# Attention scores in three PSUM banks in turn, with TensorE taking the next pair's scores ahead of the values

### What is the reference?

```python
q = (query @ Wq + bq).reshape(B, Nq, 16, 8).transpose(0, 2, 1, 3)
k = (key @ Wk + bk).reshape(B, Nk, 16, 8).transpose(0, 2, 1, 3)
v = (value @ Wv + bv).reshape(B, Nk, 16, 8).transpose(0, 2, 1, 3)
attn = softmax(einsum('bhqd,bhkd->bhqk', q, k) * SCALE)
out = einsum('bhqk,bhkd->bhqd', attn, v) ... @ Wo + bo
```

```python
hid = relu(einsum('bsh,ehf->bsef', h, W1))          # layer 1; layer 2 is gated, layer 3 has biases
expert_out = einsum('bsef,efh->bseh', hid, W2)
out = sum(top2 of expert_out * top2_w)
```

### Which lines change?

Scores now use three banks in slots 0 to 23 and 88 to 127 (the list THREE): A, up[3] and U in turn, by the number of the quad. In those slots PE issues the scores of slot S+1 inside slot S, behind the second half of the tiles and ahead of `weigh_values`, and waits there for the exponentials of the first quad of slot S only. To free bank U, the tiles of segments 1 and 6 put every up product into bank G, and each up product waits for the hidden layer of the tile before it. `nmax` has four entries in place of two. Waits at the borders keep U free of both uses at once.

```diff
+THREE = list(range(0, SPAN[2][0])) + list(range(SPAN[5][1], PAIRS * len(CHAIN)))
-        nmax = sb("nmax", [P, 2, T])
+        nmax = sb("nmax", [P, 4, T])
-        scores_in = [A4, up[3][:, :].rearrange("p (t d) -> p t d", t=T)]
+        U4 = U[:, :].rearrange("p (t d) -> p t d", t=T)
+        F4 = up[3][:, :].rearrange("p (t d) -> p t d", t=T)
+        def scores_in(K, g, q):
+            Q = QUADS * CHAIN.index((K, g)) + q
+            if Q // 2 not in THREE:
+                return [A4, F4][Q % 2]
+            if Q // 2 < SPAN[2][0]:
+                return [A4, F4, U4][Q % 3]
+            return [U4, A4, F4][(Q - 2 * SPAN[5][1]) % 3]
...
         def up_of(n):
-            return G if TILES[n][0] == 2 or n % 2 == 0 else U
+            beside = FIRST[1] <= n < FIRST[2] or FIRST[6] <= n < FIRST[7]
+            return G if TILES[n][0] == 2 or beside or n % 2 == 0 else U
...
             def scores(K, g, r):
-                pe.wait_ge(exp_done.sem, exp_done.at(K, g, 2 * r))
+                S = PAIRS * CHAIN.index((K, g)) + r
+                pe.wait_ge(exp_done.sem, exp_done.at(K, g, 2 * r - (S - 1 in THREE or S in THREE)))
+                if S == 1:
+                    pe.wait_ge(tile_h, FIRST[1])
+                if S == SPAN[5][1]:
+                    pe.wait_ge(tile_h, FIRST[6])
...
             def tile_up(n):
-                both = L == 2 or n and TILES[n - 1][0] == 2
+                bank_g = up_of(n)
                 if L == 2 and TILES[n - 1][0] == 2:
                     pe.wait_ge(tile_w, GATED_NO[n])
-                elif n > (not both):
-                    pe.wait_ge(tile_h, n if both else n - 1)
-                bank_g = up_of(n)
+                else:
+                    same = [k for k in range(n) if up_of(k) is bank_g or bank_g is U and TILES[k][0] == 2]
+                    if same:
+                        pe.wait_ge(tile_h, same[-1] + 1)
+                if n == FIRST[2]:
+                    pe.wait_ge(exp_done.sem, exp_done.at(*CHAIN[SPAN[2][0] // PAIRS], 0))
+                if bank_g is U and n > FIRST[2]:
+                    pe.wait_ge(exp_done.sem, exp_done.at(3, GROUPS - 1, QUADS))
...
             def slot(S):                                  # PE
-                if now:
+                early = lambda S: S in THREE and S - 1 in THREE
+                if now and not early(S):
                     scores(*now, r)
...
                 tile_turns(second)
+                if early(S + 1):
+                    following, _, _, rf = around(S + 1)
+                    scores(*following, rf)
                 if last and rl % 2:
                     weigh_values(*last, rl // 2)
...
-                    ... scores_in[i][:, h, :], ACT.Exp, bias=nmax[:, i, h:h + 1],
+                    ... scores_in(K, g, q)[:, h, :], ACT.Exp, bias=nmax[:, q % 4, h:h + 1],
...
-                dve.tensor_reduce(nmax[:, i, :], scores_in[i], AX.X, ALU.max, negate=True)\
+                dve.tensor_reduce(nmax[:, (2 * r + i) % 4, :], scores_in(K, g, 2 * r + i), AX.X, ALU.max, negate=True)\
```

More of the change, by code:

```diff
@@ L767, in scores @@
                     rows = slice(32 * j, 32 * j + 32)
-                    pe.matmul(scores_in[i], qT[rows, g % 2, c], kbd[rows, g % 2, :, c], start=True, stop=True)\
+                    pe.matmul(scores_in(K, g, 2 * r + i), qT[rows, g % 2, c], kbd[rows, g % 2, :, c], start=True, stop=True)\
                         .then_inc(score.sem, 1)
@@ L1125, in exponentials @@
                 for h in range(T):
-                    ins = act.activation(prob[:, q % 4, h, :], scores_in[i][:, h, :], ACT.Exp, bias=nmax[:, i, h:h + 1],
+                    ins = act.activation(prob[:, q % 4, h, :], scores_in(K, g, q)[:, h, :], ACT.Exp, bias=nmax[:, q % 4, h:h + 1],
                                          accum_out=sums[:, t % 2, T * j + h:T * j + h + 1])
```

### Where does the old version spend its time?

The page is one execution under the profiler, slowest core; times in us unless marked ns, Lnnn a source line. Parts: engine busy times, 40 slices in busy tenths (PEclk is TensorE's granted clock), DMA queues, the critical chain, the costliest instruction groups (busy, mean ns, idle before and its releaser), DMA issues.

```text
span 2232.9 us, 35721 instructions
## 1 busy us (share of the span) xinstructions
PE 1874.8 (84%) x11048; PEld 1341.4 (60%) x11048; DVE 1247.0 (56%) x3395; ACT 1052.2 (47%) x3404; POOL 888.5 (40%) x891
## 2 busy tenths in 40 slices
PE   3999989999899896887888899888799888887773
PEld 1555555555555686665666678656678644564463
DVE  2456575575655533455566667666667645565542
ACT  1444434344343331665665544556544555675331
POOL 1565776766667503203321330322220332234415
PEclk9999999999999897998998899989899855796597
DMA  4505205122310396543100648100648100661385
GB/s 141 202 4 192 74 9 183 51 89 55 91 63 27 105 300 201 161 134 122 32 16 8 234 143 318 35 16 9 236 145 313 34 21 13 179 177 32 99 262 154
DMA packets 162552, 261.34 MB, mean 117 GB/s; under 512 B 23564, under 2 KB 96590, under 8 KB 161998
## 3 DMA queue, kind: packets, MB, share of 16 engines
q1 hardware_dynamic: 137406, 228.10, 31.4%
q0 software_dynamic: 12288, 25.19, 3.7%
q10 hardware_dynamic: 12672, 5.77, 0.9%
HBM read 195.03 MB, written 82.00 MB: 124 GB/s over the span
## 4 chain that ended last, share of the span: by engine, by line
PE 56%; DVE 16%; ACT 9%; issue 8%; POOL 7%; DMA 3%; SPq 1%; ACTq 0%; POOLq 0%; DVEq 0%
PE up L883 9%; PE Y L962 8%; PE up L944 7%; PE A L768 6%; PE Y L892 5%; ACT prob L1126 4%; PE B L776 4%; PE D L786 3%; PE up L949 3%; DVE nmax L1324 2%; POOL list L1748 2%; ACT probT L1132 2%; DVE xn L1293 1%; POOL hid L1803 1%; DVE tg L1540 1%
## 5 line engine op out<-in xcount | busy, mean ns | idle before, releaser
L1803 POOL TENSOR_TENSOR hid<-tg,uc 112x512 f32<-112x512 f32 x192 | 249.3, 1300 | 186.4 <-ACT uc L1181 147.0
L1132 ACT ACTIVATE probT<-B 128x512 f32<-128x512 f32 x256 | 156.4, 611 | 327.7 <-PE B L776 327.7
L1748 POOL DMA_INDIRECT list<-xn,pos x192 | 191.1, 995 | 300.8 <-DVE pos L1466 249.4
L892 PEld LDWEIGHTS Y<-wd,hid 112*128 112x128 f32 x1536 | 203.1, 195 | 143.2 <-issue 110.6
L1540 DVE SCALAR_TENSOR_TENSOR tg<-tg,up 112x512 f32<-112x512 f32 x192 | 131.5, 685 | 226.5 <-ACT tg L1177 226.0
L1177 ACT ACTIVATE tg<-up 112x512 f32<-112x512 f32 x192 | 114.8, 598 | 262.5 <-PE up L883 217.7
L892 PE MATMUL Y<-wd,hid 112*128 112x128 f32 x1536 | 210.7, 281 | 32.1 <-DVE ytmp L1550 18.9
L776 PEld LDWEIGHTS B<-const,prob 128*128 128x128 f32 x1024 | 134.1, 162 | 149.9 <-issue 147.5
L1324 DVE TENSOR_REDUCE nmax<-A 128x4 f32<-128x512 f32 x128 | 88.1, 689 | 238.8 <-PE up L768 238.8
L776 PE MATMUL B<-const,prob 128*128 128x128 f32 x1024 | 194.3, 321 | 18.1 <-ACT probT L1132 18.1
L883 PE MATMUL up<-x2T,wg 128*112 128x512 f32 x384 | 205.7, 617 | 2.0 <-DVE tg L1540 2.0
(11 more groups left out here) (236 smaller groups left out, 4098.7 us busy)
## 6 DMA issues: line engine op xcount, KB each, us to landing
w_tile<-wt SPq DMA_DIRECT2D x45, 768.0 KB, 6.6
list<-w_tile SPq DMA_DIRECT2D x21, 1536.0 KB, 13.2
w_tile<-wt SPq DMA_DIRECT2D x45, 512.0 KB, 4.9
w_tile<-wt SPq DMA_DIRECT2D x50, 321.0 KB, 3.8
wg<-list SPq DMA_DIRECT2D x248, 64.0 KB, 3.6
wd<-wt SPq DMA_DIRECT2D x17, 768.0 KB
list<-wu SPq DMA_DIRECT2D x160, 64.0 KB, 4.3
wd<-wt SPq DMA_DIRECT2D x17, 512.0 KB
```

The lines of the kernel that those rows point to most:

```text
L892: mm = pe.matmul(Y4[:, t, :], hid[0:rows, i % HRING, t * P:(t + 1) * P], wd[0:rows, i, :], start=(c == 0 and t == 0), stop=(c == PER_UNIT[ ...
L1132: act.activation(probT[:, (2 * r + i) % 4, :, :], B4[:, :, :], ACT.Copy).then_inc(probT_done.sem, 1)
L1748: pool.indirect_dma_start(out=list_to(K, g)[:, :], in_=xn2[:, t, :], in_offset=None, out_offset=bass.IndirectOffsetOnAxis(ap=pos[:, g, s, ...
L1803: pool.tensor_tensor(hid[0:rows, i % HRING, :], tg[0:rows, i % 2, :], uc[0:rows, i % 2, :], ALU.mult).then_inc(hid_ready.sem, 1)
```

### How long did it take before?

| | |
|---|---|
| median of three runs | 2223.28 us (2218.76 to 2228.55) |
| profiled execution | 2234.72 us, its span 2232.9 us |
| busy, share of the span | PE 84%, PEld 60%, DVE 56%, ACT 47%, POOL 40% |
| mean granted TensorE clock | 0.897 |
| slots 0 to 23 | 904.28 to 1100.79 us of the span |
| slots 88 to 104 | 1763.85 to 1903.34 us |
| slots 105 to 118 | 1903.34 to 2029.44 us |
| slots 119 to 127 | 2029.44 to 2099.67 us |

### Faster or slower?

Run time went down by 1.5%.

The changed kernel takes 2188.34 us (median of 4 runs, 2185.99 to 2197.17), the kernel before 2223.89 us in the same comparison (4 runs, 2218.76 to 2228.55): ratio 0.9848, interval 0.9813 to 0.9883, faster by 35.6 us (1.5 per cent, clear of the interval). Predicted were 2189 us. The total is right; of the three kinds of stage that make it up, two are not.

The account below looks back on a forecast made before the run. PE was taken to bound the four changed stages, idle 96.3 us; gains of 22 + 7 + 5 = 34 us gave 2200.7 us from the profiled execution, 2189 us as median (11.4 us lower), range 2140 to 2210 us.

Parts of the forecast that it names:

- 13 of idle time and 9 of clock: Slots 0 to 23: early scores fill PE's waits, 13 us; fewer clock drops, 9 us; stage 22 us shorter.
- The feared cost of bank G: Slots 0 to 23: almost nothing expected from up products waiting for hidden layers; if not, 8 us.
- at half clock 1.65 + 2.04 + 2.01 + 1.94 = 7.64 us: Slots without tiles: new loop at half clock, against 7.56 us before; only 5 us gained in these stages.
- The term of 2.04 us: Half-clock loop, read in slot 96: one quad of exponentials to the next scores takes 2.04 us.
- 4.85 us against 5.69: Full-clock loop: T0 to exponential, one quad of exponentials, scores, values take 4.85 us, against a slot of 5.69 us.
- Will the clock rise? The rows say no: Slots 88 to 104 and 119 to 127: clock stays near 0.53; it had fallen with PE busy 2.81 of 3.41 us.
- the first rival: Clock rises in the stages without tiles, 0.8 or more and 170 us together; 72 us gained, 2151 us; chance 0.2.
- 10 + 3 - 8 = 5: Slots 105 to 118: 10 us less down-product waits, 3 us less values' waits, 8 us new up-product waits.
- 2 us from the clock: Slots 105 to 118: clock gives 2 us, part of the stage's forecast gain of 7 us.
- The slower rival: Slots 0 to 23 and 105 to 118: further up products wait up to 2.2 us each; 2275 us; chance 0.09.
- The scatter and gather chain does not shrink: First scatter to combine's end stays 25.4 us; in slots 0 to 23 it binds for one group.
- Nothing to see: Rival: values wait for the same evacuation, the next combine takes the gain; 5 us remain, 2218 us; chance 0.11.

Follow-up runs that it names:

- number 5: Changed kernel's three score banks and one tile bank, but each slot's scores left at its start; 2222.44 us, ratio 0.998 to the kernel before.
- number 6: Changed kernel with the early scores behind the slot's values instead of ahead of them; 2216.67 us, ratio 0.9955 to the kernel before.
- number 4: Kernel before with the tiles of segments 1 and 6 in one bank, scores as before; 2231.94 us, ratio 1.0021.
- number 1: Changed kernel without the change in slots 105 to 118, whose tiles keep two banks; 2181.04 us, ratio 0.9793 to the kernel before.
- number 10: Changed kernel with the scores of slots 110 and 118 alone left at the slot's start; 2185.25 us, ratio 0.982 to the kernel before.
- number 7: Kernel before with four extra 128x128 matmuls, result unread, in every slot without tiles; 2203.47 us, ratio 0.9884.
- number 8: number 1 with four extra 128x128 matmuls, result unread, in every slot without tiles; 2169.57 us, ratio 0.9747 to the kernel before.
- number 9: Kernel before with early scores and the one tile bank in slots 105 to 118 only; 2236.02 us, ratio 1.003.
- number 11: number 10 with the extra unread matmuls of number 8 in the slots without tiles; 2175.44 us, ratio 0.9784 to the kernel before.

### Why was the prediction right, and where it was not?

*The sum.* 34 us were forecast and 35.6 measured, but as 20.6 - 6.3 + 35.7 = 50.0 us in the three kinds of stage; all other code took 2.5 us more, which leaves 47.5 us between the two profiled spans. The rest lies in the executions: that of before stands 10.8 us above its median of 2223.89, that of the changed kernel 1.1 us below its own. That the total agreed was luck: slots 88 to 104 and 119 to 126 gave 30.7 us more than forecast, slots 105 to 118 13.3 us less, and the kernel before was profiled in an execution slower than its median.

*Slots 0 to 23, right.* Forecast 22 us as 13 of idle time and 9 of clock; measured 20.6 as 14.4 and 6.2. For the idle time the cause is the one given: the early scores fill the values' wait. Numbers 5 and 6 show it from two sides: with the old order or with the scores behind the values, the values wait 17.7 and 15.6 us, and PE's idle time stays at 31.7 and 31.4 us. The forecast 7 us for that wait was 4.1. That fewer idle stretches raise the clock is not shown: number 5 has the 6 us of busy time with its values still waiting, and in the six kernels with the changed order here PE is busy for 149.07 to 156.10 us, at clocks of 0.97 to 0.93. The feared cost of bank G is absent (number 4).

*Slots 88 to 104 and 119 to 127, wrong: "at half clock 1.65 + 2.04 + 2.01 + 1.94 = 7.64 us".* The term of 2.04 us was mis-sized. In the earlier trace rows the scores start at 1837.74, where the values issued at 1835.88 leave PE: they had waited for PE, not for the exponentials. Slot 104 of the changed kernel, still at a clock of 0.50, shows the step by itself:

```profile
1859.51 0.36 ACT L1157 ACTIVATE prob<-up,nmax 128x128 f32<-128x128 f32 x1
...
1861.06 1.22 PE L788 MATMUL A<-kbd,qT 32*128 32x512 f32 x1 [0.22 <-ACT prob L1157]
...
1863.07 1.94 PE L806 MATMUL D<-probT,va 128*32 128x512 f32 x8
...
1864.93 1.12 PE L796 MATMUL B<-const,prob 128*128 128x128 f32 x4
...
1866.58 0.36 ACT L1157 ACTIVATE prob<-A,nmax 128x128 f32<-128x128 f32 x1
```

One quad of exponentials to scores takes 1861.06 - 1859.51 = 1.55 us, as at full clock, and the slot 7.07 us; with 1.55 in place of 2.04 the sum is 7.15 us. The slots of other pairs get shorter at 0.50 too, as the changed kernel and numbers 1, 6 and 10 show where they run at that clock. In slots 88 to 104 the loop so gives three times 0.49 (pair 0), two times 0.43, 0.53, 1.53 and 0.34 (pairs 1, 2, 3 and 7), and 0.60 and 1.07 in slots 93 and 101 (pair 5): 8.8 us. That leaves 12.2 of the 21.0 us to the clock, an estimate that stands beside the 13.5 us of number 7. At full clock the loop was forecast rightly: 4.85 us against 5.69, where slot 96 of numbers 8 and 7 took 4.80 and 5.68.

*"Will the clock rise? The rows say no", wrong.* It rose to 0.71 and 0.75. The row with 2.81 of 3.41 us busy showed that one busy stretch didn't keep the clock in the old order; it couldn't show what another order does, and the sentence that the same work follows in the same order left out that the scores had gone from between the values and the transpositions. Number 5 (new banks, old order, 0.52) and number 6 (scores back behind the values, 0.56) put it on this order. The clock also makes the slot of pair 4, rightly said to be bound by PE's own products, shorter: slot 92 went from 11.86 to 7.71 us at 0.89. So the first rival, given 0.2, nearly held here: the two stages with slot 127 last about 173 us together (119.89 and 53.38), where 170 was its mark, though its 0.8 was not reached. The Trainium skill ("TensorE: Matmul & The Clock Gate", section "HAM oscillation — how this bites in real kernels") tells of long waits for DMA that take the clock down, and advises a loop order that does more matmuls ahead of each wait, so that the clock stays up. The runs agree in part: matmuls put into the gaps raised the clock to 0.82 (number 7). But the longest gap on PE in slots 88 to 104 of the kernel before is 2.23 us, at a clock of 0.52, and the idle time of the stage as a whole did not fall with the higher clock (24.3 us before, 27.0 in the changed kernel, 27.6 in number 7). So which gap counts, the runs do not show.

*Slots 105 to 118, wrong in sign.* Forecast -7 us, measured +6.3 (number 9: +3.5). The idle time fell, by 3.9 us where 10 + 3 - 8 = 5 were forecast, and "2 us from the clock" was the step that failed: PE's busy time grew by 10.3 us at a lower clock. The other terms had the right sign and were too large, as the twelve slots show: the one bank costs 2.7 us (numbers 4 and 5) and not 8, and the early scores give 3.3 to 3.5 us (numbers 10 and 11 against number 4) and not 13. The slower rival had the mechanism, an up product behind a hidden layer behind exponentials, and took it for every further turn at up to 2.2 us. A long wait of that kind stands in slot 110 alone, behind the key projection, and it costs less by its own 2.6 us than by the clock that falls after it. Numbers 4 and 10 show that the loss needs the scores ahead of the projection. That it needs the one bank as well is read from the wait in slot 110; no run has early scores beside two tile banks, and slot 118 lost 1.5 us with no wait at the bank.

*Moved waits.* "The scatter and gather chain does not shrink" was right, but it binds in another place than the one named. In slot 17 `combine` waits 2.75 us for the gathers where it was 1.22 + 3.61 us, and in slots 89 and 97 of the changed kernel 4.7 and 3.7 us where it was 3.2 and 0.7.

*Nothing to see* fell, since idle time did not only move: the early scores wait 1.5 us in slots 0 to 23, the up products some 6 us in slots 105 to 118, far from the 30 us named.

### What carries over to other kernels?

When a slot is read as a loop, ask of each step whether its end waited for the step before it or for the engine: a time read where the engine was busy contains someone else's work. Where the clock is low, the order in which PE meets its waits can be worth more than the waits themselves, as in slots 88 to 104 here, and a few matmuls that nobody reads are a cheap way to find out how much. Check a total that agrees stage by stage, and look for the one slot kind where a new wait comes on top of an old one.

### What was not expected of the hardware?

132 matmuls more (as the trace counts them), whose result nobody reads, made slots 88 to 104 of the kernel before 13.5 us shorter, at a clock of 0.82 and not 0.52. A single idle stretch of 2.48 us at a clock of 1.00 was followed by 11.67 us at 0.50, and slot 110 was 6.0 us longer with it; a wait of 0.91 us in the same place was followed by no drop. But the length of one wait does not tell: in slot 118 the clock fell behind a wait of 0.86 us, and in number 6 the same wait of 2.75 us for DVE came with a drop in slot 117 and with none in slot 109. Slots 24 to 87, whose code is the same in all kernels here, took 663.07 to 675.70 us at clocks of 0.92 to 0.95, and what lies ahead of slot 0 took 896.08 to 909.72 us; that alone can blur medians against stage times. PE's idle time is no guide to the clock either: in slots 88 to 104 it was 24.3 us at 0.52 and 27.0 us at 0.71.
